# One unit less of lead for the score maxima, and NaN rows by a power-of-two scale, in a decoder block kernel

## What was changed

LEAD_UNITS goes from 9 to 8. max_transpose moves behind products_v on TensorE. On VectorE the maximum of unit u + LEAD_UNITS moves ahead of split_max in the round. The additive correction nan_fix, which made NaN out of rows with all keys masked, goes; instead the copy of the shift rows multiplies by 2^29, and the rows of k_rows that they meet hold 2^-29 where they held 1 (0x3100 is 2^-29 in bf16), so that a shift of the size of 1e30 overflows to infinity.

```diff
-LEAD_UNITS = 9
+LEAD_UNITS = 8
+SHIFT_SCALE = 2.0 ** 29
+SHIFT_UNIT = 0x31003100
...
+                        if 1 <= n <= NA:
+                            products_v(n - 1)
                         if 0 <= n + 1 < NA:
                             max_transpose(n + 1)
-                        if 1 <= n <= NA:
-                            products_v(n - 1)
...
-                act.activation(shift[:, n % 2, :], bank_t[0:2 * NH, 0:P // 2].bitcast(BF16), ACT.Copy).then_inc(nmT_taken, 1)
+                act.activation(shift[:, n % 2, :], bank_t[0:2 * NH, 0:P // 2].bitcast(BF16), ACT.Copy,
+                               scale=SHIFT_SCALE).then_inc(nmT_taken, 1)
...
-                    if n >= NB + 2:
-                        dve.wait_ge(nan_done, n - 1 - NB)
...
-                if n >= NB:
-
-                    if n >= NB + 4:
-                        dve.wait_ge(norm_done, n - 3)
-                    dve.tensor_scalar(nan_fix[:, n % 4, :], neg_max[:, n % 2, :], 1e10, 0.0, ALU.mult, ALU.mult)\
-                        .then_inc(nan_done, 1)
-
...
-                if n >= NB:
-                    dve.wait_ge(nan_done, n - NB + 1)
-                    then(dve.tensor_tensor(rden[:], rden[:], nan_fix[:, n % 4, :], ALU.add))
...
-            dve.memset(one_rows[:].bitcast(U32), ONES)
+            dve.memset(one_rows[:].bitcast(U32), SHIFT_UNIT)
...
-            maximum(8)
 
             for n in range(FIRST, TAIL):
                 for g in range(NU):
                     u = n * NU + g
+                    if 0 <= u + LEAD_UNITS < UNITS:
+                        maximum(u + LEAD_UNITS)
                     if g == 3 and 0 <= n + 2 < NA:
                         split_max(n + 2)
-                    if 0 <= u + LEAD_UNITS < UNITS:
-                        maximum(u + LEAD_UNITS)
```

More of the change, by code:

```diff
@@ L157, in decoder_block @@
         shift = sb("shift", [2 * NH, 2, P], BF16)
-        nan_fix = sb("nan_fix", [P, 4, NH], F32)
         probs = sb("probs", [P, PR, GH * P], F32)
@@ L224, in decoder_block @@
         sa_ready, max_done = sem("sa_ready"), sem("max_done")
-        nmh_done, nmT_ready, nmT_taken, nan_done = sem("nmh_done"), sem("nmT_ready"), sem("nmT_taken"), sem("nan_done")
+        nmh_done, nmT_ready, nmT_taken = sem("nmh_done"), sem("nmT_ready"), sem("nmT_taken")
         sb_ready, exp_done, masked, pv_done = sem("sb_ready"), sem("exp_done"), sem("masked"), sem("pv_done")
```

## What the kernel has to compute

```python
def decoder_block(x, ctx, mask, ...):          # x, ctx: (8, 128, 128) f32, 16 heads of 8
    x = x + self_attn(layernorm(x))            # rotary positions, softmax over 128 keys, w_proj, b_proj
    x = x + cross_attn(layernorm(x), ctx, ctx, mask)
    x = x + moe(layernorm(x))                  # 8 experts, top 2, silu(x w1) * (x w3), w2
...
# cross_attn
scores = where(causal, Q @ K.T / sqrt(8), -inf)
scores = where(mask != 0, scores, -inf)        # a row with every key masked comes out as NaN
probs = softmax(scores); out = (probs @ V) @ Wo.T
```

## The kernel as it stood

| | |
|---|---|
| median of 3 runs | 205.21 us (203.01 to 206.49) |
| profiled execution, its own time | 206.44 us |
| its span in the profile | 204.7 us |
| TensorE matmul busy | 185.0 us (90%) |
| VectorE busy | 149.4 us (73%) |
| ScalarE busy | 108.6 us (53%) |
| GpSimd busy | 91.7 us (45%) |
| negated maxima on VectorE, 64 | 42.8 us, 683 ns each |

### Profiler output for the unedited kernel

How to read it: one execution, slowest core, us unless ns; L and a number is a source line. 1 busy time by engine, 2 the same in 40 slices (tenths; PEclk the granted TensorE clock), 3 DMA queues, 4 the chain that set the end, 5 groups by cost and what they waited for, 6 DMA issues and landing times.

```text
span 204.7 us, 5137 instructions
## 1 busy us (share of the span) xinstructions
PE 185.0 (90%) x1836; PEld 152.3 (74%) x1836; DVE 149.4 (73%) x442; ACT 108.6 (53%) x232; POOL 91.7 (45%) x144
## 2 busy tenths in 40 slices
PE   6789968979999979999887699999999999999993
PEld 2489636858888868877675477788888888888882
DVE  7689758799998869999988739666557554555554
ACT  8565564777777757776566547422245223223220
POOL 7643342553222216665566654554444333344200
PEclk9999999999999999999999959999999999999999
DMA  4926877666776457774655540000000001000001
GB/s 97 260 38 138 187 167 171 132 139 139 142 150 135 107 114 151 160 157 99 143 155 159 168 144 2 0 5 0 0 0 3 0 0 51 3 0 0 0 3 51
DMA packets 32834, 18.27 MB, mean 89 GB/s; under 512 B 22738, under 2 KB 31130, under 8 KB 32810
## 3 DMA queue, kind: packets, MB, share of 16 engines
q1 hardware_dynamic: 32810, 17.95, 38.3%
HBM read 11.35 MB, written 5.77 MB: 84 GB/s over the span
## 4 chain that ended last, share of the span: by engine, by line
PE 46%; DMA 19%; DVE 19%; issue 6%; SPq 4%; POOL 4%; ACT 1%; DVEq 0%
PE bank_t L501 7%; PE bank_r L501 7%; DMA scratch<-parts_x 7%; DMA k_rows<-scratch 7%; DVE neg_max L802 5%; DMA scratch<-parts 4%; PE bank_b L487 4%; PE bank_b L489 4%; PE bank_b L488 4%; PE bank_a L488 3%; PE bank_a L489 3%; PE bank_a L487 3%; PE bank_r L457 3%; POOL rstd L1057 3%; SPq L298 3%
## 5 line engine op out<-in xcount | busy, mean ns | idle before, releaser
L802 DVE TENSOR_REDUCE neg_max<-bank_a 128x4 f32<-128x512 f32 x64 | 42.8, 683 | 8.1 <-PE bank_a L419 4.1
L730 ACT ACTIVATE probs<-bank_b 128x512 f32<-128x512 f32 x64 | 38.0, 597 | 11.4 <-PE bank_b L436 9.8
L674 ACT ACTIVATE silu_sb<-bank_a 128x512 f32<-128x512 f32 x16 | 9.6, 598 | 35.0 <-PE bank_a L489 35.0
L419 PE MATMUL bank_a<-k_rows,q_rows 96*128 96x128 bf16 x256 | 24.5, 220 | 3.9 <-DMA k_rows<-scratch 3.1
L1124 POOL TENSOR_SCALAR_AFFINE_SELECT probs<-probs 128x512 f32<-128x512 f32 x32 | 20.7, 654 | 12.2 <-ACT probs L730 12.1
L436 PE MATMUL bank_b<-q_rows,k_rows 96*128 96x128 bf16 x256 | 25.4, 224 | 0.0
L419 PEld LDWEIGHTS bank_a<-k_rows,q_rows 96*128 96x128 bf16 x256 | 16.6, 98 | 9.8 <-DMA k_rows<-scratch 4.9
L436 PEld LDWEIGHTS bank_b<-q_rows,k_rows 96*128 96x128 bf16 x256 | 19.2, 101 | 4.7 <-issue 0.6
L1091 POOL TENSOR_SCALAR w_hi<-w_sb 128x512 fp32r<-128x512 f32 x14 | 8.7, 625 | 31.1 <-PE bank_b L489 31.1
L914 DVE TENSOR_TENSOR hid<-bank_a,silu_sb 128x512 f32<-128x512 f32 x16 | 11.0, 689 | 11.2 <-ACT silu_sb L674 11.2
L914 DVE TENSOR_TENSOR hid<-bank_b,silu_sb 128x512 f32<-128x512 f32 x16 | 11.1, 692 | 11.2 <-ACT silu_sb L674 11.2
(11 more groups left out here) (149 smaller groups left out, 428.0 us busy)
## 6 DMA issues: line engine op xcount, KB each, us to landing
q_rows<-scratch SPq DMA_DIRECT2D x16, 192.0 KB, 3.7
k_rows<-scratch SPq DMA_DIRECT2D x16, 192.0 KB, 4.0
w_sb<-in_L_ffn_w_dram SPq DMA_DIRECT2D x12, 256.0 KB, 3.3
scratch<-parts SPq DMA_DIRECT2D x8, 320.0 KB, 3.8
scratch<-parts_x SPq DMA_DIRECT2D x8, 320.0 KB, 4.4
q_rows<-fresh_rows SPq DMA_DIRECT2D x8, 72.0 KB
ctx_sb<-in_ctx_dram SPq DMA_DIRECT2D x1, 512.0 KB, 4.6
res<-in_x_dram SPq DMA_DIRECT2D x1, 256.0 KB, 4.0
```

The costliest lines, as they stand in the source:

```text
L419: mm = pe.matmul(bank[:, j * P:(j + 1) * P], q_rows[:, b, h, :], k_rows[:, b, h, :], start=(n < NB or j == 0), stop=(n < NB), skip_group_c ...
L674: act.activation(silu_sb[:, c, :], up_banks[c][0][:, :], ACT.Silu).then_inc(silu_done, 1)
L730: act.activation(probs[:, u % PR, :], bank_b[u % 2][:, :], ACT.Exp, scale=SCALE)\
L802: dve.tensor_reduce(neg_max[:, n % 2, g * GH:(g + 1) * GH], bank_a[u % 2][:, :].rearrange("p (h k) -> p h k", h=GH), AX.X, ALU.max, negate ...
```

## A guess before measuring

VectorE was taken to set the masked half's pace, with TensorE's 5.4 us per batch as the next limit. Removal (2.4 to 3.2 us) and lead (0.5 to 1 us) summed to about 3.2 us off 205.2: 202.0 us, range 198.8 to 205.2.

## On the chip

Faster: a run takes 1.1% less time than it did.

The changed kernel takes 202.53 us (median of 20 runs, 201.0 to 204.99) against 204.81 us before (20 runs). The ratio of the compared runs is 0.989, with a 95% interval of 0.9865 to 0.9914, so about 2.3 us (1.8 to 2.8) are gone. The profiled execution of the changed kernel took 201.0 us with a span of 199.3 us; that of the kernel before took 206.44 us, so the two traces differ by more than the medians do, and part of what they show is this one pair of executions.

The account below looks back on a forecast made before the run.

Parts of the forecast that it names:

- the removal: Masked batches, VectorE: without the nan_fix addition and product, 0.3 to 0.4 us less in each of eight, 2.4 to 3.2 us.
- the lead: Attention, score products: one unit less of lead makes late k_rows hold TensorE less, 0.5 to 1 us off.
- VectorE sets the pace of the masked half: Masked half: two batches took 11.86 us, VectorE busy 10.69; taking work out of VectorE shortens the period.
- TensorE's 5.4 us: Masked half: TensorE's work per 5.93 us batch, the limit to which less VectorE work can shorten the period.
- The 0.22 us: Masked batch, VectorE: time from the nan_fix addition (itself 0.18 us) until the division behind it starts, counted as removed.
- The waits for k_rows: TensorE waited 3.1 us in three places, the longest 1.4 us; about 1.4 us can be hidden in each.
- The maxima's transpose loses nothing: TensorE, attention: the transpose's later place costs nothing, as its result is wanted a batch later.
- the copy of bank_r starts later: ScalarE, 16 batches: behind the shift copy (0.25 us), it starts about 0.5 us later; some 8 us if nothing absorbs it.
- The 210 us of the rival: ScalarE's order delays the bank_r copy, some 8 us lost against 3.2 us won; slower by over 2% given 0.04.

## Looking back

### Why the prediction held in its sum and not in its terms

**The main cause.** The 2.3 us come from the NaN part, the removal of VectorE's two small operations per masked batch. That part alone, with lead and order as before, took 201.26 us against 204.39 us (ratio 0.9825, 0.9781 to 0.9868); the lead and the order alone took 204.31 us (ratio 0.9998, 0.9971 to 1.0025). The prediction's 202.0 us was near the measured 202.53 us by luck in part: the removal was worth more than its term, the lead nothing, and both together less than the removal alone. Its terms, 2.4 to 3.2 us and 0.5 to 1 us, also add up to 2.9 to 4.2 us, of which it took 3.2 us.

**VectorE sets the pace of the masked half, TensorE's 5.4 us stand behind it.** This held in the main. With GpSimd's select on the probabilities left out, VectorE was held up less and the masked batch fell from 5.98 us to 5.39 us, with TensorE busy for 10.63 us of two batches' 10.78 us. And with spare products in TensorE's waits, 11.67 us of work in place of 10.46 us, two batches took 11.81 us in place of 11.85 us, so TensorE was not the limit before. But VectorE was itself held up, by GpSimd, and so less work for it did not shorten the period by as much.

**Removal: 0.3 to 0.4 us in each of eight batches, 2.4 to 3.2 us.** The sum was of the right size, 3.6 us (2.7 to 4.5) for the part alone, but not for the reason given. The steady masked period fell by 0.11 us only, from 5.93 to 5.82 us. With the addition alone left out it was 5.78 us, so that the product adds nothing to it that these traces show. The rest came in the last batches, for which the prediction had no term: before, TensorE's granted clock fell to 1.2 GHz behind a wait of 1.14 us for the normalisation at 116 us, and two batches took 12.48 us at a mean clock of 0.73; without the NaN operations the wait in that place was gone, the clock stayed at 1.0, and the same two batches took 9.56 us. With VectorE's work unchanged and spare products in TensorE's waits they took 10.14 us at a clock of 1.0, so 2.3 of these 2.9 us are the clock's in these traces. Over the runs, the spare products took the kernel before to 203.16 us from 204.68 us, ratio 0.9936 (0.9895 to 0.9978), with a clock of 0.997 to 1.0.

So some 1.3 us of the 3.6 us can be had by the clock alone. About 2.3 us are left by difference, an estimate with wide intervals on both sides, and no run shows them as VectorE's own time. That more than the clock is gained, the changed kernel's runs say too: 14 of its 19 compared ones had a mean clock of 0.992 or less, as all 40 runs of the kernel before had for which it is known, and their median is 202.66 us, still about 2 us less than before. With the addition alone left out the kernel was 1.7 us faster (ratio 0.9916, 0.9882 to 0.9951); its seven runs at a clock of 0.992 or less have a median of 203.20 us, 1.3 us less than that of the kernel before beside it, 204.49 us in its compared runs. The 0.22 us that the prediction gave the addition per batch are not confirmed as its own time, as the steady period shows 0.15 us. Why the clock stays up more often with less work on VectorE is not shown: the length of TensorE's waits does not decide it (last section).

**Lead: 0.5 to 1 us.** This is the step that failed. The lead and the order alone gave nothing, at most 0.6 us either way. The waits for k_rows that it was to hide, 3.1 us in the trace that the step was read from, are mostly that one execution's: three other traces with a lead of nine have 1.0 to 1.9 us of them from 28 to 84 us, and four with a lead of eight 0.8 to 1.9 us. The start did get shorter, 5.58 us in place of 6.32 us between the first two divisions; but there the new order also spares TensorE a wait of 0.45 us for split_max, whose second step took 0.17 us in place of 0.72 us beside GpSimd, so the gain is not shown to be the lead's.

In the masked half the new order costs time. In it split_max stands behind a maximum, and one of its two steps then runs beside GpSimd's select: 0.56 us in place of 0.35 us for the first step, or 0.57 us in place of 0.18 us for the second; in the batch compared the two steps together took 0.74 us with the new order and 0.53 us with the old, with nan_fix and without. The masked period was 6.26 us with the new order and nan_fix, 5.93 us with the old; without nan_fix it was 5.98 us with the new and 5.82 us with the old. The prediction looked at transfers and TensorE for this part and not at what GpSimd does beside VectorE.

**The maxima's transpose loses nothing, and the copy of bank_r starts later without harm.** Both held, nearly. The load of TensorE's stationary operand waited once, for 0.3 us, for the shift rows that the transpose delivers. The copy started 0.27 us after the products had ended (98.42 and 98.15 us), not 0.5 us, and TensorE's waits for it between 75 and 126 us summed to 0.7 us, against 0.3 us before. The 210 us of the rival did not come near.

**What stays open.** The changed kernel (202.53 us, ratio 0.989) seems slower than the NaN part alone (201.26 us, ratio 0.9825), but the two were timed in different sets of runs and their intervals just touch. Two causes are at hand: the collision named above, and the clock, which was 0.997 or more in five of 19 compared runs of the changed kernel and in four of five of the NaN part. At such a clock four of those five runs of the changed kernel took 201.0 to 201.2 us, and three of the four of the NaN part 200.9 us, which speaks for the clock. Filling TensorE's waits in the changed kernel was meant to decide it and did not: 202.24 us, with the clock up in two of six runs only.

### What to carry to other kernels

Ahead of counting what leaves an engine, look at what runs beside the operations that stay: an operation of 0.18 us that was moved beside a select of 0.64 us on GpSimd took 0.57 us, and the profile booked the wait as busy time. A wait that a forecast is to win back is better read from several executions: the 3.1 us used here were 1.0 to 1.9 us in three other executions with the same lead. Where TensorE waits for a small chain on another engine, its waits can cost twice, once as idle time and once by the clock behind them (here 2.2 us of busy time in one stretch), so a short operation taken off that chain can bring more than its own length. When a change has two parts, time each alone: here one had the whole gain and the other, given credit in the forecast, had none.

### What the runs showed of the hardware that was not expected

- The granted clock fell behind short waits: before, after waits of 0.28, 1.14 and 0.40 us, the 32 products took 1.90 us in place of 1.09 us. The length of these waits does not decide it: in the profiled execution of the changed kernel waits of 0.40, 1.06 and 0.40 us in the same place were followed by a clock of 1.0, while with GpSimd's select left out it fell to 1.2 GHz behind 0.40, 0.38 and 0.40 us (a mean of 0.84 over the two batches). The changed kernel:

```profile
110.79 0.63 PE L570 MATMUL bank_m<-consts,r_sb 128*128 128x128 f32 x4 [0.40 <-ACT r_sb L727]
112.49 0.30 PE L577 MATMUL bank_t<-consts,xn 128*128 128x128 f32 x1 [1.06 <-DVE xn L794]
113.41 0.36 PE L600 MATMUL bank_n<-gate_sb,x1T 128*128 128x8 f32 x2 [0.40 <-ACT x1T L749]
114.72 1.06 PE L458 MATMUL bank_r<-probs,v_aug 128*9 128x128 f32 x32
```

The select left out:

```profile
108.39 0.63 PE L567 MATMUL bank_m<-consts,r_sb 128*128 128x128 f32 x4 [0.40 <-ACT r_sb L724]
109.39 0.30 PE L574 MATMUL bank_t<-consts,xn 128*128 128x128 f32 x1 [0.38 <-DVE xn L791]
110.32 0.36 PE L597 MATMUL bank_n<-gate_sb,x1T 128*128 128x8 f32 x2 [0.40 <-ACT x1T L746]
111.98 1.90 PE L455 MATMUL bank_r<-probs,v_aug 128*9 128x128 f32 x32
```

- A small VectorE operation can get longer when it meets one of GpSimd: in the trace of the kernel before, the first step of split_max took 0.16 to 0.62 us and the second 0.17 to 0.72 us, while the maxima, which read the matmul's bank, took 0.66 to 0.69 us. With the select left out, both steps took at most 0.18 us in all eight masked batches.
